# A decoder's second attention, its expert gathers and its collection, rescheduled

## What was changed

- Experts: the first gather stays in the dispatch, those of the other buffers are issued at the start of the multiplication; from then on a tile's gather is issued as soon as the tile that had its buffer was transposed, one tile earlier in GpSimd's queue than before.
- Collection: groups of two tiles in place of four.
- Layer 1's attention: GpSimd keeps five products of queries and keys in each group and loses the products of weights and values of samples 2 and 3. ScalarE makes these, one activation for each head (64 columns, the weight as its scale), in pieces between its copies of the next group. VectorE adds them during the next group's scores. TensorE's queue has the queries and keys of the next group, then the turning and projection of this one, then the values of the next. In the last group VectorE makes the two products of the last sample.
- Left out of the diff below: lists of the semaphores that the expert stages of layer 0 used, which the DMA-issuing engine clears at the start of layer 1's experts.

```diff
--- before.py
+++ after.py
...
@@ -936,8 +946,7 @@
             if layer == 1:
                 pool.wait_ge(g["xr1_stored"], g["xr1_stores"])
             pool.wait_ge(index_ready, 2)
-            for i in range(XR[layer] - 1):
-                gather(pool, i)
+            gather(pool, 0)
 
         @block.scalar
         def _(act):
...
@@ -1099,11 +1110,12 @@
                 pool.indirect_dma_start(out=ys[:, :], out_offset=bass.IndirectOffsetOnAxis(ap=target[:, i:i + 1].bitcast(U32), axis=0),
                                         in_=y[:, i % YN, :], in_offset=None).then_inc(y_stored[i % YN], 16)
 
+            for i in range(1, XN):
+                gather(pool, i)
             for i in range(NT + 1):
-                if i + XN - 1 < NT:
-                    if i >= 1:
-                        pool.wait_ge(xT_done, i)
-                    gather(pool, i + XN - 1)
+                if i + XN < NT:
+                    pool.wait_ge(xT_done, i + 1)
+                    gather(pool, i + XN)
                 if i >= 1:
                     scatter(i - 1)
                 if layer == 0:
@@ -1227,7 +1239,7 @@
 
     C = layer + 1
     ys, X = g["ys%d" % layer], g["X"]
-    GROUP = 4
+    GROUP = 2
     GROUPS = T // GROUP
     ctx = ExitStack()
     with ctx:
...
@@ -1387,8 +1401,9 @@
         xT = sb("xT", [P, B, KD, P])
         qkv = sb("qkv", [P, 2, B, 3 * P1])
         prod = sb("prod", [P, 2, P1])
-        pp = sb("pp", [P, 2, P1])
-        sc = sb("sc", [P, B, B, H1])
+        pp = sb("pp", [P, P1])
+        wp = sb("wp", [P, 2, P1])
+        sc = sb("sc", [P, 2, B, B, H1])
         mx = sb("mx", [P, B, H1])
         o = sb("o", [P, B, P1])
         oT = sb("oT", [P, 2, KF, P])
@@ -1397,7 +1412,7 @@
         chain = sem("chain")
         ring_done, ring_free = sem("ring_done"), sem("ring_free")
         pp_ready, pp_used, sc_ready, ex_ready, attn_ready = sem("pp_ready"), sem("pp_used"), sem("sc_ready"), sem("ex_ready"), sem("attn_ready")
-        third_added, o_ready = sem("third_added"), sem("o_ready")
...
+        def share(grp, s, t):
+
+            return sc[:, grp % 2, s, t, :, None].to_broadcast([P, H1, HD1])
 
         def rstd(pool, grp):
 
...
@@ -1444,26 +1461,12 @@
                 for k, i in enumerate(POOL_PAIRS):
                     s, t = PAIRS[i]
                     pool.wait_ge(ring_free, grp * USES + TURNED + 4 * (max(s, t) + 1))
-                    if k == 0:
-                        if grp >= 1:
-                            pool.wait_ge(third_added, grp * B)
-                            pool.wait_ge(o_ready, grp * B)
-                    elif k >= 2:
-                        pool.wait_ge(pp_used, grp * NP + k - 1)
-                    nc.gpsimd.tensor_tensor(by_head(pp[:, k % 2, :]), heads(grp, s, 0), heads(grp, t, 1), ALU.mult)\
-                        .then_inc(pp_ready, 1)
-                if grp >= 1:
-                    rstd(pool, grp - 1)
-                for s in range(B):
-                    if s == 0:
-                        pool.wait_ge(attn_ready, grp + 1)
-                        pool.wait_ge(ring_free, (grp + 1) * USES)
-                        pool.wait_ge(pp_used, (grp + 1) * NP)
-                    for t in (2, 3):
-                        if s >= 1:
-                            pool.wait_ge(third_added if t == 2 else o_ready, grp * B + s)
-                        nc.gpsimd.tensor_tensor(by_head(pp[:, t % 2, :]), heads(grp, t, 2), share(s, t), ALU.mult)\
-                            .then_inc(pp_ready, 1)
+                    if grp * NP + k >= 1:
+                        pool.wait_ge(pp_used, grp * NP + k)
+                    nc.gpsimd.tensor_tensor(by_head(pp[:]), heads(grp, s, 0), heads(grp, t, 1), ALU.mult).then_inc(pp_ready, 1)
+                    if k == 0 and grp >= 2:
+                        rstd(pool, grp - 2)
+            rstd(pool, J - 2)
             rstd(pool, J - 1)
 
         @block.scalar
@@ -1481,22 +1484,57 @@
                         act.wait_ge(o_ready, (grp - 1) * B)
                 nc.scalar.copy(dst, PS[:, n % RING, :]).then_inc(ring_free, 1)
 
+            def weigh(grp, part):
+
+                s, t, q = part // 8, 2 + part // 4 % 2, part % 4
+                if part == 0:
+                    act.wait_ge(attn_ready, grp + 1)
+                if s == 0 and q == 0:
+                    act.wait_ge(ring_free, grp * USES + QK + 2 * t + 2)
+                if q == 0 and grp + s >= 1:
+                    act.wait_ge(third_added if t == 2 else o_ready, grp * B + s)
+                for h in range(4 * q, 4 * q + 4):
+                    ins = nc.scalar.activation(wp[:, t % 2, h * HD1:(h + 1) * HD1],
+                                               qkv[:, grp % 2, t, 2 * P1 + h * HD1:2 * P1 + (h + 1) * HD1],
+                                               ACT.Copy, scale=sc[:, grp % 2, s, t, h:h + 1])
+                if q == 3:
+                    ins.then_inc(wp_ready, 1)
+
+            def turned(grp, s):
+                n = grp * B + s
+                act.wait_ge(oT_done, n + 1)
+                if n >= 2:
+                    act.wait_ge(proj_done, n - 1)
+                nc.scalar.copy(oT[:, s % 2].rearrange("p c n -> p (c n)"),
+                               PS[:, OB:OB + 2, :].rearrange("p b n -> p (b n)")).then_inc(oT_ready, 1)
+
             for u in range(USES):
                 move(0, u)
-            for grp in range(J):
+            def weigh_to(grp, made, end):
+                for part in range(made, end):
+                    weigh(grp, part)
+                return max(made, end)
+
+            def exponent(grp):
+                act.wait_ge(sc_ready, grp + 1)
+                nc.scalar.activation(sc[:, grp % 2], sc[:, grp % 2], ACT.Exp, scale=HD1 ** -0.5).then_inc(ex_ready, 1)
+
+            exponent(0)
+            for grp in range(J - 1):
+                made = 0
                 for u in range(USES):
-                    if grp + 1 < J:
-                        move(grp + 1, u)
-                    if u == (3 if grp == 0 else 11):
-                        act.wait_ge(sc_ready, grp + 1)
-                        nc.scalar.activation(sc[:], sc[:], ACT.Exp, scale=HD1 ** -0.5).then_inc(ex_ready, 1)
-                for s in range(B):
-                    n = grp * B + s
-                    act.wait_ge(oT_done, n + 1)
-                    if n >= 2:
-                        act.wait_ge(proj_done, n - 1)
-                    nc.scalar.copy(oT[:, s % 2].rearrange("p c n -> p (c n)"),
-                                   PS[:, OB:OB + 2, :].rearrange("p b n -> p (b n)")).then_inc(oT_ready, 1)
+                    if u == QK:
+                        for s in range(B):
+                            turned(grp, s)
+                        exponent(grp + 1)
+                    move(grp + 1, u)
+                    made = weigh_to(grp, made, min(made + (0 if u < 2 else 3 if u < 6 else 2), 16 if u < 6 else 24 if u < 10 else 32))
+            made = 0
+            for s in range(B):
+                while made < min(24, 8 * s + 16):
+                    weigh(J - 1, made)
+                    made += 1
+                turned(J - 1, s)
 
         @block.vector
...
@@ -1530,60 +1569,90 @@
                 s, t = PAIRS[i]
                 if i in POOL_PAIRS:
                     k = POOL_PAIRS.index(i)
-                    dve.wait_ge(pp_ready, grp * (NP + 2 * B) + k + 1)
-                    nc.vector.reduce_sum(sc[:, s, t, :], by_head(pp[:, k % 2, :]), AX_X).then_inc(pp_used, 1)
+                    dve.wait_ge(pp_ready, grp * NP + k + 1)
+                    nc.vector.reduce_sum(sc[:, grp % 2, s, t, :], by_head(pp[:]), AX_X).then_inc(pp_used, 1)
                 else:
                     dve.wait_ge(chain, product)
-                    token(nc.vector.reduce_sum(sc[:, s, t, :], by_head(prod[:, own(i) % 2, :]), AX_X))
+                    token(nc.vector.reduce_sum(sc[:, grp % 2, s, t, :], by_head(prod[:, own(i) % 2, :]), AX_X))
 
             def own(i):
 
                 return i - sum(p < i for p in POOL_PAIRS)
...
+
+            def first_two(grp, s):
+
+                if grp >= 1:
+                    dve.wait_ge(oT_done, (grp - 1) * B + s + 1)
+                link(nc.vector.tensor_tensor(by_head(o[:, s, :]), heads(grp, 0, 2), share(grp, s, 0), ALU.mult))
+                link(nc.vector.tensor_tensor(by_head(prod[:, s % 2, :]), heads(grp, 1, 2), share(grp, s, 1), ALU.mult))
+                nc.vector.tensor_tensor(o[:, s, :], o[:, s, :], prod[:, s % 2, :], ALU.add).then_inc(own_ready, 1)
+
+            def add(grp, s, t):
+
+                m = grp * B + s
+                dve.wait_ge(wp_ready, 2 * m + t - 1)
+                dve.wait_ge(own_ready if t == 2 else third_added, m + 1)
+                nc.vector.tensor_tensor(o[:, s, :], o[:, s, :], wp[:, t % 2, :], ALU.add)\
+                    .then_inc(third_added if t == 2 else o_ready, 1)
 
             for grp in range(J):
                 product = {}
```

(108 more changed lines are left out.)

## The computation

```python
# layer 0: one expert of 8 per token
x = layernorm(x + attn0(x)); x = layernorm(x + xattn0(x, ctx))
h = relu(layernorm(x) @ W1[idx] + b1[idx])          # 256 -> 1024
x = layernorm(x + (h @ W2[idx] + b2[idx]) * gate)   # 1024 -> 256
# layer 1: attention over the batch, 16 heads of 64: for each of the 512
# positions, the 4 samples attend to each other
qkv = x @ in_proj.T + bias                          # 256 -> 3 * 1024
attn = softmax(q k^T / 8) over the 4 samples        # 4 x 4 for each head and position
x = layernorm(x + (attn @ v) @ out_proj.T + bias)
x = layernorm(x + cross(ctx, x))
# layer 1: two experts of 8 per token
x = layernorm(x + sum of 2: gate * (gelu(x @ w1[e] + b1[e]) @ w2[e] + b2[e]))
```

## The kernel as it stood

| | before |
|---|---|
| time, median of 3 (lowest to highest) | 2505.41 us (2494.01 to 2506.86) |
| the profiled execution's time, and its span | 2506.49 us, 2504.7 us |
| TensorE matmul, weight load: busy | 2048.3 us (82%), 1418.6 us (57%) |
| VectorE, ScalarE, GpSimd: busy | 1663.0 us (66%), 1011.3 us (40%), 1016.6 us (41%) |
| DMA | 93.26 MB, mean 37 GB/s |
| 420 to 560 us (layer 0's experts): PE, DVE, ACT, POOL busy, TensorE's granted clock | 112.03, 52.57, 11.29, 33.95 us of 140, 0.95 |
| 680 to 1000 us (layer 1's attention), the same | 245.77, 282.31, 60.51, 146.12 us of 320, 0.89 |
| 2200 to 2440 us (layer 1's experts), the same | 240.00, 54.52, 84.27, 65.37 us of 240, 1.00 |

### One profiled run, no edit

How to read it: one execution, slowest core, us unless ns; L and a number is a source line. 1 busy time by engine, 2 the same in 40 slices (tenths; PEclk the granted TensorE clock), 3 DMA queues, 4 the chain that set the end, 5 groups by cost and what they waited for, 6 DMA issues and landing times. The chain is left out here.

```text
span 2504.7 us, 35270 instructions
## 1 busy us (share of the span) xinstructions
PE 2048.3 (82%) x12728; PEld 1418.6 (57%) x12728; DVE 1663.0 (66%) x2539; ACT 1011.3 (40%) x1662; POOL 1016.6 (41%) x720
## 2 busy tenths in 40 slices
PE   7888857785999944687889888997989997499993
PEld 4555646673344433455556555665656664499992
DVE  5687743343679997489778887888778886422223
ACT  3333210001222210465666566754766674133332
POOL 2232221221344443055456645754566664122221
PEclk9999968897999976789999899998999998699996
DMA  3110044201000000200000000000000000351113
GB/s 143 36 36 20 12 171 158 76 31 59 1 0 0 1 0 3 84 1 1 12 17 1 9 1 27 1 1 9 1 1 1 9 1 1 142 202 35 39 37 109
DMA packets 36455, 93.26 MB, mean 37 GB/s; under 512 B 5160, under 2 KB 24124, under 8 KB 31679
## 3 DMA queue, kind: packets, MB, share of 16 engines
q1 hardware_dynamic: 30206, 74.72, 8.3%
q0 software_dynamic: 6080, 16.29, 1.9%
HBM read 76.56 MB, written 14.44 MB: 36 GB/s over the span
## 5 line engine op out<-in xcount | busy, mean ns | idle before, releaser
L1893 POOL TENSOR_TENSOR x_total<-x_total,x_pt 128x1024 f32<-128x1024 f32 x186 | 438.9, 2360 | 196.9 <-ACT x_pt L1952 180.7
L1973 ACT ACTIVATE x_pt<-PS,x_maskf 128x512 f32<-128x512 f32 x544 | 332.3, 687 | 181.8 <-PE PS L2241 181.4
L2055 DVE TENSOR_TENSOR PS<-x_pt,PS 128x512 f32<-128x512 f32 x480 | 333.2, 694 | 73.7 <-ACT x_pt L1973 36.5
L2212 PE MATMUL PS<-x_pt,x_vs 128*64 128x256 f32 x2176 | 287.9, 406 | 78.3 <-ACT x_pt L1952 72.4
L2073 DVE TENSOR_TENSOR x_pt<-x_pt,PS 128x1024 f32<-128x1024 f32 x320 | 320.5, 1052 | 0.7 <-PE PS L2259 0.7
L1952 ACT ACTIVATE x_pt<-x_pt 128x1536 f32<-128x1536 f32 (+1 forms) x160 | 266.1, 1664 | 50.7 <-DVE x_pt L2073 50.4
L2241 PE MATMUL PS<-x_qs,x_ks 64*128 64x256 f32 x2176 | 281.9, 395 | 1.5 <-ACT x_pt L1973 1.5
L2212 PEld LDWEIGHTS PS<-x_pt,x_vs 128*64 128x64 f32 x2176 | 154.3, 144 | 206.9 <-ACT x_pt L1952 78.4
L1131 PEld LDWEIGHTS PS<-m_xT,m_own 128*128 128x128 f32 x1984 | 235.3, 195 | 9.4 <-DVE m_own L1207 6.4
L1131 PE MATMUL PS<-m_xT,m_own 128*128 128x128 f32 x1984 | 236.3, 278 | 5.1 <-DVE m_own L1207 5.1
L2241 PEld LDWEIGHTS PS<-x_qs,x_ks 64*128 64x128 f32 x2176 | 199.5, 189 | 65.3 <-issue 39.8
(11 more groups left out here) (267 smaller groups left out, 2936.4 us busy)
## 6 DMA issues: line engine op xcount, KB each, us to landing
f_w<-in_L_ffn_w SPq DMA_DIRECT2D x32, 1024.0 KB, 6.9
a_ctxT<-in_ctxT SPq DMA_DIRECT2D x8, 800.5 KB, 4.3
f_w<-ys SPq DMA_DIRECT2D x12, 512.0 KB, 6.4
x_cx<-in_ctx SPq DMA_DIRECT2D x4, 1536.0 KB
l_w<-in_L_attn_w SPq DMA_DIRECT2D x6, 512.0 KB, 6.5
a_xT<-in_xT SPq DMA_DIRECT2D x4, 512.0 KB, 5.2
X<-in_x SPq DMA_DIRECT2D x1, 2048.0 KB, 10.8
xr<-a_xn SPq DMA_DIRECT2D x16, 128.0 KB, 1.7
```

The source lines that it names most:

```text
L1893: ins = nc.gpsimd.tensor_tensor(total2[:], first, tile[:, 2 * k + 2:2 * k + 4, :], ALU.add)
L1973: nc.scalar.activation(pt[:, s % 2, t, :].rearrange("p (h n) -> p h n", h=2), PS[:, first:first + 2, half], ACT.Identity, bias=maskf[:, b ...
L2055: ins = nc.vector.tensor_tensor(acc, tile, acc, ALU.max)
L2212: mm = nc.tensor.matmul(PS[h * HDX:(h + 1) * HDX, AVB, 0:QN], vs[:, p % 2, t, h * HDX:(h + 1) * HDX], pt[:, u % 2, t, h * QN:(h + 1) * QN] ...
```

## Expected

The prediction took TensorE, waiting for data, to bound layer 0's experts and VectorE layer 1's attention, with collection shortened too: 2505 - 40 - 14 - 5 = 2446 us, range 2412 to 2482 us.

## On the chip

Change in run time: -3.4%.

The changed kernel takes 2418.68 us (median of 4, 2417.6 to 2419.66) against 2505.68 us before: a ratio of 0.9663, 95% interval 0.9634 to 0.9692, about 87 us less.

The account below looks back on a forecast made before the run.

Parts of the forecast that it names:

- The waits for gathered rows, 40 us: Layer 0's experts: TensorE's transposes waited 43.4 us for gathers; issuing a tile earlier should nearly remove this, 40 us off.
- Layer 1's experts gain nothing: Experts of layer 1: the longer ring shows no such gather waits that could be placed there, so no gain.
- VectorE is the attention's bound: Layer 1's attention: VectorE's products fall from 2919 to 1225 ns; 14 us comes off, mostly at start and tail.
- the forecast's sign that VectorE is the bound: Layer 1's attention: TensorE's transposes of its output stood idle 65.0 us, nearly all for VectorE's sums.
- TensorE's work leaves little more than its idle time: Layer 1's attention: TensorE's projections alone take 192.1 us, so little more than its idle time can come back.
- ScalarE at most 36 us per group: Layer 1's attention, first three groups: 128 small activations each, 0.28 us apiece, at most 36 us per group.
- Collection, 5 us: Last stage: two-tile groups halve ScalarE's norms and VectorE's sums in a row; GpSimd's fixed costs eat part; 5 us off.
- The rival: Attention: ScalarE's queue holds up TensorE's ring, 15 us per group, 60 in all; half the gather waits go; 2540 us; slower 0.04.

## Afterwards

### Why the prediction was right in part and wrong in part

The forecast was 2446 us, 59 less than before; measured were 2418.7, 87 less. The main cause of the outcome is the time between the issue of a gather and its use in layer 0's experts, which makes 55.8 of the 87 us: with the gathers' part of the change alone the kernel took 2450.3 us against 2504.8, and with the gathers left alone and only TensorE's transposes moved one product later it took 2451.2. The measured time lies within the forecast's range, 7 us above its lower end. For the attention that is luck: its gain came from a cause to which the forecast had given no price.

- *The waits for gathered rows, 40 us.* The mechanism held: they went from 43.4 us in layer 0 to 6.6, and all of TensorE's idle time in that stage from 59.3 to 19.9 us, 39.4 less. Mis-sized is the stage: it shrank by 55.8 us. The other 16.6 us are TensorE's own busy time at the same 1150 multiplications, 186.7 to 170.1 us. Most of it is the clock: behind five of the 19 waits, those of 3.44 to 5.33 us, TensorE worked for a time at 1.2 GHz in place of 2.4, and the 16 multiplications there took 5.34 to 6.35 us in place of 3.65, 11.3 us more in all. Behind the 13 waits of under 2 us they kept their 3.65 to 3.72 us. The forecast took the idle time alone.
- *Layer 1's experts gain nothing.* They lost 3.7 us. Its steady tiles were free of such waits, as said, but the first tiles had been gathered together during the dispatch; now the second's gather waits for the end of the dispatch, and TensorE stood 6.84 us for it. The forecast gave that part of the change no price, and layer 0 pays it too: its first product starts 12.1 us after the row indices and not 7.8.
- *VectorE is the attention's bound, and a part of what its products get shorter, 14 us, comes back, at the start and the tail.* The durations were right: VectorE's products fell from 2919 and 2498 ns to 1225 and 1220, and its busy time in the stage by 48 us. The step from there to the time failed. With ScalarE's products put back on GpSimd, and VectorE at 78.8 us of work per group again, the kernel took 2418.8 us, the same as the changed one. All but some 1.5 of the stage's 30.7 us came from the new order of the queues and what goes with it, and the gain lies in one place, the period between the first two groups' softmaxes, 103.8 to 70.5 us; the start did not move (58.6 and 58.8 us), the tail by 2.5. In that period VectorE had stood 17.7 us for the output projections of the first group, which come late in TensorE's queue, with scores already waiting behind them in its own, and 5.7 us for an exponent in ScalarE's queue. With only VectorE's use of those projections moved later in its queue the kernel took 2498.7 us, 6 less, since VectorE then waited 15.5 us for the next exponent; with the exponent moved too it took 2485.9 us, and the stage 20 us less, with every operation on its old engine. Of the 65.0 us for which TensorE's transposes stood idle, the forecast's sign that VectorE is the bound, 55.5 us lay in the tail.
- *TensorE's work leaves little more than its idle time.* Held: it was busy for 309.0 us of the stage before and 309.6 after, and the steady groups stayed at 82 to 85 us, with TensorE busy 76 to 79 of them and VectorE only 67.6.
- *ScalarE at most 36 us per group.* Held: 480 activations were busy for 120.1 us, 0.25 us each, 32 us for the 128 of a group. One alone has 349 ns in the mean, so they overlap. The Trainium skill ("ScalarE: Activation LUTs", in the section "What ACT_TABLE_LOAD costs") puts such an activation at 186 ns and 0.833 ns per column, 93 ns more for a scale read from memory and 93 ns of overlap between neighbours; an estimate from that page is 332 ns alone and 239 in a row. The trace's 349 and 250 ns are some 5% above these.
- *Collection, 5 us.* Mis-sized: 1.3 and 0.7 us. VectorE, not ScalarE or GpSimd, is the bound, without a gap from group to group; two tiles at a time cost it 23.1 us in layer 1 (1.0 of them a wait) where four at a time cost 20.6, and that ate most of the earlier start and of the shorter end.

The rival, that ScalarE's queue would hold up the four PSUM banks into which TensorE projects, by 15 us per group, did not come in that size: the two steady periods grew by 4.2 and 0.7 us. Its mechanism is there at another place. TensorE stands 5.1 us in each steady group for ScalarE's copy of the turned output, against 1.2 us with the products on GpSimd, and is busy for 2 us longer.

### What to carry to other kernels

When an engine waits in every turn of a loop, look at each wait and at the work behind it, and not at the mean: here 13 short waits cost no more than themselves, and five longer ones cost some 2 us of slower work each on top. Count the time from the issue of a transfer to its use: moving the use was as good here as moving the issue. In a pipeline of in-order queues, look at the one period that is longer than the others, and at what stands in front of whom there, before taking work off the busiest engine; and after taking a wait away, look for it in the next queue. Check what an edit does to the first turn of its loop, in each stage that shares the code.

### What the runs showed of the hardware

VectorE's operations on two tiles in SBUF are held up by GpSimd's: the 30 additions of 128 x 1024 numbers took 1321 ns in the mean where ScalarE makes the weighted products, and 2129 ns where GpSimd makes them in the same order; VectorE's own weighted products took 2919 ns beside GpSimd before and 1225 after. The Trainium skill ("SBUF — State Buffer", section "Who interferes with whom") says that such an operation contends with one of GpSimd's that reads SBUF, for a read port that the two share. The durations agree. What had not been expected is how little being held up costs here, 1.5 us of the stage: with VectorE's work per group at 78.8 us or at 67.6, the steady groups took 82 to 85 us, with TensorE busy 74 to 79 of them.

TensorE's clock fell only behind some of its stops. In layer 0's experts before, the granted clock was 1.00 behind a wait of 1.52 us and 0.56 behind the next, of 3.44 us, and the same 16 multiplications took 3.65 and 6.26 us.
